# Loads of head 0's operands move from the sync engine to GpSimd, in a four-layer transformer kernel

**Profiler page.** The page is one execution under the profiler, slowest core; times in us unless marked ns, Lnnn a source line. Parts: engine busy times, 40 slices in busy tenths (PEclk is TensorE's granted clock), DMA queues, the critical chain, the costliest instruction groups (busy, mean ns, idle before and its releaser), DMA issues. The chain is left out here.

```text
span 1724.2 us, 41013 instructions
## 1 busy us (share of the span) xinstructions
PE 1575.8 (91%) x14986; PEld 806.4 (47%) x14986; DVE 1386.4 (80%) x2941; ACT 1190.6 (69%) x2469; POOL 791.5 (46%) x605
## 2 busy tenths in 40 slices
PE   6499999999999999977999998999999989789887
PEld 4122222223322223243777775667776755444454
DVE  6689999999999999746999996689999969444355
ACT  6168888888888888864887885268887843555521
POOL 1331211111222214247888893288888835644301
PEclk9579999999999999987999999999999999999999
DMA  5203111000000000121223222322242222000001
GB/s 176 64 19 130 34 34 40 20 20 20 20 21 20 20 21 20 30 65 39 56 61 84 56 58 50 95 50 57 55 98 60 53 59 74 1 1 2 1 16 34
DMA packets 124655, 79.10 MB, mean 46 GB/s; under 512 B 50656, under 2 KB 111354, under 8 KB 124202
## 3 DMA queue, kind: packets, MB, share of 16 engines
q1 hardware_dynamic: 123258, 75.76, 16.6%
q10 hardware_dynamic: 1200, 0.73, 0.2%
HBM read 42.56 MB, written 16.79 MB: 34 GB/s over the span
## 5 line engine op out<-in xcount | busy, mean ns | idle before, releaser
L1201 DVE TENSOR_REDUCE hd_top<-hd_pX 128x1 f32<-128x512 f32 x1024 | 624.2, 682 | 41.7 <-PE hd_pX L1037 41.5
L1169 ACT ACTIVATE hd_E<-hd_pS 128x1024 f32<-128x1024 f32 x512 | 524.5, 1025 | 84.2 <-PE hd_pS L1053 62.4
L1037 PE MATMUL hd_pX<-l_K,l_Q 48*128 48x512 bf16 x1024 | 343.6, 397 | 27.2 <-PEq L469 22.4
L1070 PE MATMUL hd_pO<-hd_E,l_V 128*32 128x256 f32 x4096 | 328.5, 393 | 18.2 <-ACT hd_O L1144 18.2
L1053 PE MATMUL hd_pS<-l_Q,l_K 50*128 50x512 bf16 x1024 | 311.5, 385 | 2.3 <-DMA l_Q<-hd_negp 1.4
L981 POOL TENSOR_TENSOR hd_inv<-hd_OS,hd_minus 128x16 f32<-128x16 f32 x31 | 90.1, 2907 | 439.7 <-ACT hd_OS L1157 427.1
L1915 POOL TENSOR_TENSOR w_inv<-w_ss,w_mhalf 128x16 f32<-128x16 f32 x64 | 186.4, 2913 | 0.0
L1809 ACT ACTIVATE w_pS<-w_pS,w_nb 128x128 f32<-128x128 f32 x512 | 178.4, 364 | 7.0 <-DVE w_nb L2001 5.2
L1904 POOL TENSOR_TENSOR w_C<-w_C,w_N 128x1024 f32<-128x1024 f32 x64 | 151.2, 2362 | 62.0 <-DVE w_N L1975 61.9
L1070 PEld LDWEIGHTS hd_pO<-hd_E,l_V 128*32 128x32 f32 x4096 | 81.9, 108 | 172.7 <-issue 124.3
L1053 PEld LDWEIGHTS hd_pS<-l_Q,l_K 50*128 50x128 bf16 x1024 | 59.0, 94 | 197.9 <-issue 185.5
(11 more groups left out here) (291 smaller groups left out, 2785.0 us busy)
## 6 DMA issues: line engine op xcount, KB each, us to landing
w_VA<-w_V SPq DMA_DIRECT2D x127, 128.0 KB, 2.3
l_Q<-q_parts SPq DMA_DIRECT2D x183, 32.0 KB
l_K<-k_parts SPq DMA_DIRECT2D x171, 32.0 KB
m<-early_rows SPq DMA_DIRECT2D x64, 64.0 KB, 1.7
f_H<-m SPq DMA_DIRECT2D x32, 128.0 KB, 2.6
f_X<-m SPq DMA_DIRECT2D x16, 256.0 KB, 3.1
q_parts<-pj_ptq SPq DMA_DIRECT2D x8, 384.0 KB, 3.3
k_parts<-pj_ptk SPq DMA_DIRECT2D x8, 384.0 KB, 3.9
```

Source lines behind the costliest of these rows:

```text
L1037: nc.tensor.matmul(px[:, :], Q[m.j][rows, m.z, b, t * P:(t + 1) * P], K[m.j][rows, b, k * 512:(k + 1) * 512], start=True, stop=True).then_ ...
L1070: last = nc.tensor.matmul(pO[VW * b:VW * b + VW, cols], V[n.j][:, b * NT + g, :], E[g % SLOTS][:, b, cols], start=(g == 0 and half == 0), ...
L1169: nc.scalar.activation(E[g % SLOTS][:, 2 * k:2 * k + 2, :], pS[k][:, :, :], ACT.Exp).then_inc(exped[k], 1)
L1201: nc.vector.tensor_reduce(top2[m.z][:, ROW_ORDER[q], k:k + 1], pX[slot][:, :], AX.X, ALU.max).then_inc(topped, 1)
```

**Starting point.**

| what | value |
|---|---|
| time, median of 3 runs (lowest to highest) | 1727.46 us (1723.37 to 1727.94) |
| the profiled execution's own time / its span | 1726.01 us / 1724.2 us |
| mean granted TensorE clock over the span | 0.961 |
| busy share of the span: TensorE, VectorE, ScalarE, GpSimd | 91%, 80%, 69%, 46% |
| projection stage, 0 to 63.40 us: TensorE, VectorE, ScalarE, GpSimd busy | 30.07, 34.08, 29.21, 7.29 us |
| the same stage: mean busy share of the 16 DMA engines | 0.49 |

**Reference program.**

```python
# embedding: (4, 1024, 128), HEADS = 16, HDIM = 8
q = split_heads(embedding @ Wq + bq)
k = split_heads(embedding @ Wk + bk)
v = split_heads(embedding @ Wv + bv)
scores = jnp.einsum('bhqd,bhkd->bhqk', q, k) / sqrt(HDIM)
attn = softmax(scores, axis=-1)
av = jnp.einsum('bhqk,bhkd->bhqd', attn, v)
out = av.transpose(0, 2, 1, 3).reshape(b, s, e) @ Wo + bo
```

**Change tried.** GpSimd, which issued no DMA before, now waits for the landed stores and issues the loads of batches 0 to 2, except the queries of batch 2, which stay with the sync engine. Of the last batch, the first chunk (chunk 6) also goes over DRAM: its queries on the sync engine, its keys on GpSimd. Only the last chunk (7) goes directly from SBUF, three bands of q and three of k on the sync engine, the other three of each on ScalarE's queue. That makes 18 loads on GpSimd, 6 loads and 6 direct transfers on the sync engine, and 6 direct transfers on ScalarE, in place of 18, 15 and 9 on two queues. Head 0 still needs all of them before the barrier.

```diff
@@ -456,7 +456,7 @@
         zeroed = s.sem("zeroed")
         bias_scaled = s.sem("bias_scaled")
         cleared = s.sem("cleared")
-        first_in = s.sem("first_in")
+        first_in, batch_in = s.sem("first_in"), s.sem("batch_in")
         x_in = s.sems("x_in")
         x_turned = s.sem("x_turned")
         xt_ready = s.sem("xt_ready")
@@ -469,24 +469,30 @@
         with nc.Block() as block:
             RUNS = [(0, 3), (3, 2), (5, 1)]
 
-            def keys_of(eng, b):
+            def keys_of(eng, b, signal, cols=slice(0, S)):
 
                 for part, (band, n) in enumerate(RUNS):
                     first = GROUP_ROWS * (b // GB) + band * HD
-                    of_head = k_parts[part:part + 1, 0:HD, b * S:(b + 1) * S].broadcast_to([n, HD, S])
-                    eng.dma_start(K[0][first:first + n * HD, b % GB, :], of_head).then_inc(first_in, 16)
-
-            def queries_of(eng, b):
+                    of_head = k_parts[part:part + 1, 0:HD, b * S + cols.start:b * S + cols.stop]
+                    eng.dma_start(K[0][first:first + n * HD, b % GB, cols], of_head.broadcast_to([n, HD, cols.stop - cols.start]))\
+                        .then_inc(signal, 16)
+
+            def queries_of(eng, b, signal, halves=slice(0, 2)):
 
                 for band, n in RUNS:
                     first = GROUP_ROWS * (b // GB) + band * HD
-                    of_head = q_parts[0:n, 0:HD, :].rearrange("a r (z b t) -> a r z b t", z=2, b=B)[:, :, :, b, :]
-                    eng.dma_start(Q[0][first:first + n * HD, :, b % GB, :], of_head).then_inc(first_in, 16)
-
-            def last_batch(eng, n, c, bands):
-
+                    of_head = q_parts[0:n, 0:HD, :].rearrange("a r (z b t) -> a r z b t", z=2, b=B)[:, :, halves, b, :]
+                    eng.dma_start(Q[0][first:first + n * HD, halves, b % GB, :], of_head).then_inc(signal, 16)
+
+            def landed(eng, n, c):
+                for j in range(2):
+                    if c - (c - j) % 2 >= 0:
+                        eng.wait_ge(stored[n][j], 16 * ((c - (c - j) % 2) // 2 + 1))
+
+            def last_chunk(eng, n, bands):
+
+                c, j = CHUNKS - 1, 1
                 eng.wait_ge(split[n], c + 1)
-                j = c % 2
                 for band in bands:
                     first = GROUP_ROWS * (GROUPS - 1) + band * HD
                     part = PART_PAIRS[band][0 if n == "q" else 1]
@@ -510,10 +516,6 @@
                     sp.wait_ge(split[n], c + 1)
                     sp.dma_start(dst.rearrange("a p t -> p a t")[:, :, place * CH:(place + 1) * CH], PT[n][:, c % 2])\
                         .then_inc(stored[n][c % 2], 16)
-
-                def landed(n, c):
-                    for j in range(2):
-                        sp.wait_ge(stored[n][j], 16 * (c // 2 + 1))
 
                 kept.load_ident(sp, a)
                 load(0)
@@ -524,25 +526,24 @@
                 load(2)
                 load(3)
                 sp.wait_ge(cleared, 2)
-                for c in range(CHUNKS):
-                    b = (c - 1) // 2
+                for c in range(CHUNKS - 1):
                     store("q", c)
-                    if c == CHUNKS - 1:
-                        last_batch(sp, "q", c, ALL)
                     store("k", c)
                     if c + 4 < CHUNKS:
                         load(c + 4)
-                    if c % 2 and b < BATCHES:
-                        landed("k", c)
-                        keys_of(sp, b)
-                    if c % 2 == 0 and c > 0:
-                        landed("q", c - 1)
-                        queries_of(sp, b)
-                last_batch(sp, "q", CHUNKS - 2, ALL)
-                last_batch(sp, "k", CHUNKS - 1, ALL[:3])
+                    if c == CHUNKS - 3:
+                        landed(sp, "q", c)
+                        queries_of(sp, BATCHES - 1, first_in)
+                landed(sp, "q", CHUNKS - 2)
+                queries_of(sp, B - 1, first_in, slice(0, 1))
+                store("q", CHUNKS - 1)
+                last_chunk(sp, "q", ALL[:3])
+                store("k", CHUNKS - 1)
+                last_chunk(sp, "k", ALL[:3])
                 for n in "qk":
-                    landed(n, CHUNKS - 1)
-                sp.wait_ge(first_in, 16 * (2 * len(RUNS) * BATCHES + 4 * len(PART_PAIRS)))
+                    landed(sp, n, CHUNKS - 1)
+                sp.wait_ge(first_in, 16 * (2 * len(RUNS) + 2 * len(PART_PAIRS)))
+                sp.wait_ge(batch_in, 16 * (2 * len(RUNS) * B - 2 * len(RUNS)))
                 sp.wait_ge(zeroed, 16 * len(zero_rows))
 
             @block.tensor
@@ -615,8 +616,8 @@
                         take_turned(c + 2)
                 act.wait_ge(v_in, 16 * 2)
                 act.wait_ge(cleared, 2)
-                last_batch(act, "k", CHUNKS - 2, ALL)
-                last_batch(act, "k", CHUNKS - 1, ALL[3:])
+                last_chunk(act, "q", ALL[3:])
+                last_chunk(act, "k", ALL[3:])
 
             @block.vector
             def _(dve):
@@ -640,9 +641,18 @@
             def _(pool):
                 for j in range(2):
                     nc.gpsimd.memset(K[j][:, :, :], 1.0)
-                    nc.gpsimd.memset(Q[j][:, :, :, :], 0.0).then_inc(cleared, 2)
+                    nc.gpsimd.memset(Q[j][:, :, :, :], 0.0).then_inc(cleared, 1)
                     if j == 0:
                         pool.wait_ge(kept.dve_step, kept.FIRST_ANGLES)
+                pool.wait_ge(cleared, 2)
+                for b in range(BATCHES):
+                    landed(pool, "k", 2 * b + 1)
+                    keys_of(pool, b, batch_in)
+                    if b + 1 < BATCHES:
+                        landed(pool, "q", 2 * b + 1)
+                        queries_of(pool, b, batch_in)
+                landed(pool, "k", CHUNKS - 2)
+                keys_of(pool, B - 1, batch_in, slice(0, CH))
 
 
 
```

**Effect.** The edit saved 0.77% of the run time.

| what | before | after |
|---|---|---|
| time, median (lowest to highest) | 1727.45 us (1723.37 to 1727.94, 4 runs) | 1713.56 us (1711.24 to 1714.72, 4 runs) |
| ratio, with 95% interval | | 0.9923 (0.9904 to 0.9942) |
| span of the profiled execution / its own time | 1724.2 / 1726.01 us | 1712.1 / 1714.17 us |
| first matmul of the heads | 63.40 us | 51.33 us |
| from there to the end of the span | 1660.8 us | 1660.8 us |

The kernel is faster, by 13.9 us between the medians; by the interval of the ratio it is between 10 and 17 us, and the two profiled spans differ by 12.1. All of these 12.1 us lie before the first matmul of the heads, which comes 12.07 us earlier; behind it the two executions take the same time to a tenth of a microsecond.

What follows compares the result with a forecast made beforehand. The prediction took the projection to be bound by the sync engine, not arithmetic: heads at 51.6 instead of 63.40 us save 11.8, less 2 for later landing stores leaves about 9.8, giving 1718 us, 8 times in 10 between 1712 and 1727.

Steps and rivals of the forecast that it cites:

- the projection is bound by the sync engine, whose stores stood behind waits: Projection stage: chunk 2's q, split at 20.60 us, is stored only at 23.67; last split at 47.60 instead of about 41.7.
- the sync engine's chain still ends last, with the heads at 51.6 us: Before the heads: sync engine's last issue at 49.4 us, plus 2.15 us to the heads' start; 11.8 us saved.
- 2 us are to be taken off for stores that land later in denser traffic: Projection stage: 2 us subtracted from the 11.8 us saved, for later landing stores, leaving about 9.8 us.
- the 41.7 that was worked out: Last split's end without buffer stalls: 20.60 us plus 5 chunks at 3.83, plus about 1.9 for k.
- GpSimd's issues hide unless they cost 2.2 us each: Projection stage: 18 issues from about 22 us take 17.6 us and hide; at 2.2 us each they eat the whole gain.
- The dearer case: GpSimd issues at 2.6 us each run from 22 to 68.8 us, heads start at 71; slower overall had chance 0.10.
- everything behind the barrier shifts as it is: From the heads on: everything moves earlier unchanged, so about 9.8 us of saving remain in the total time.

**Why the prediction was right.**

The forecast was 1718 us, 9.8 us saved, with a range of 1712 to 1727. The measured median is 1713.56 us, 13.9 us saved, and 12.1 us by the two profiled spans.

**The main cause.** The heads start 12.07 us earlier (63.40 to 51.33 us), because the sync engine no longer waits for landed keys ahead of the next stores, and because fewer issues stand in its row behind the last split, VectorE's cutting of the last chunk's k into three parts. The last split ends 3.97 us earlier (47.60 to 43.63), and from it to the heads' first matmul it is 7.70 us instead of 15.80. With GpSimd's loads alone (the last batch's transfers as before) the heads start 7.70 us earlier and the kernel took 1717.72 us. With the last batch's transfers alone (chunk 6 over DRAM, chunk 7 directly on two queues, every load left on the sync engine) they start 2.32 us earlier and it took 1723.9 us. The kernel before took 1726.09 us in the round of these runs.

**That the projection is bound by the sync engine, whose stores stood behind waits: right.** Before, its queue waited 8.6 us for landed keys, and ScalarE 5.7 us for buffers whose stores were late. With the last batch's transfers changed and every load left on the sync engine, but issued one chunk later so that the data had landed, the last split ended at 44.10 us and the kernel took 1719.62 us. So 6.54 us of the earlier start of the heads (63.40 to 56.86) come without GpSimd; 4.22 of them (3.76 if both are counted from the split of chunk 2's q) are the later issue of the loads, for with the same loads in the old order the heads started at 61.08. The Trainium skill ("DMA: Bandwidth & Descriptors", section "Issuing engines are not separate DMA queues") says that issuing from several engines saves only the time on the sequencer, usually small beside the transfer. By that rule the move would save at most the 11.51 us that the sync engine had spent on issuing the 15 loads from DRAM that moved, as far as they lay on the path (an estimate, from the trace before). That trace shows another cost that the rule leaves out, the waits in front of the issues, 8.6 us on the queue that also had to store.

**That the sync engine's chain still ends last, with the heads at 51.6 us: right, the closeness partly by luck.** It was worked out as chunk 5's landed q, three loads, chunk 6's landed q, three half loads (of chunk 6's queries), two stores and six direct transfers (from SBUF to SBUF). Measured, the heads start at 51.33. When the remaining six loads were moved to GpSimd too, they started at 48.65, which shows that this chain was the last. That the forecast came within 0.3 us is partly luck, for its terms missed both ways: chunk 5's q was split 1.5 us later than put (33.63 instead of 32.1), and the two stores and six direct transfers took 5.6 us where 4.8 had been put. In return two stores landed after 2.98 and 2.92 us where 3.3 had been put, the three loads took 2.33 and the half loads 1.95 where 2.93 each had been put, and the last step, from the last issue to the matmul, took 1.83 instead of 2.15.

**That 2 us are to be taken off for stores that land later in denser traffic: the step that failed.** The DMA engines were busier, 0.61 of the stage instead of 0.49, but the stores landed sooner: the median for q was 2.9 us instead of 3.3, for k 3.2 instead of 3.9. The last split did end 1.9 us later than the 41.7 that was worked out, but not because stores landed late: VectorE's two idle times on the way, 0.93 and 0.46 us, lead back through ScalarE to TensorE's matmuls. Of the 1.5 us at chunk 5's q, 0.66 were there at chunk 2's q (split at 21.26 instead of 20.60), before GpSimd issued its first load at 22.99. The rest came with a load of tokens: TensorE turns chunk 6's before it projects chunk 5, and waited for them.

```profile
19.19 0.66 PE L557 MATMUL pj_pT<-kept_ident,pj_X 128*128 128x128 f32 x4 [0.24 <-DMA pj_X<-in_L_attn_embedding_dram]
...
23.62 0.49 SPq L511 DMA_DIRECT2D pj_X<-in_L_attn_embedding_dram  x1
...
28.38 0.65 PE L557 MATMUL pj_pT<-kept_ident,pj_X 128*128 128x128 f32 x4 [2.07 <-DMA pj_X<-in_L_attn_embedding_dram]
```

The buffer for these tokens was free at 19.85, when chunk 4's had been turned, but their load stood behind chunk 2's stores in the sync engine's row and was issued at 23.62: the same kind of cost, still in the kernel. The granted TensorE clock fell with the wait, from 1.00 (26.0 to 28.3 us) to 0.66 (28.3 to 33.3), and the pair of matmuls for chunk 5's k took 1.91 us, where most took 1.02. What an earlier load would give was not tested. Without the deduction the forecast would have been 1715.7 us.

**That GpSimd's issues hide unless they cost 2.2 us each: right that they hide.** They took 0.64 us each, against 0.66 for a direct transfer and 0.98 for a load of queries on the sync engine before, and the last of them ended 4.35 us before the sync engine's. The dearer case, 2.6 us each with a time of 1735 us, did not come, and no run tested the bound of 2.2.

**That everything behind the barrier shifts as it is: right.** From the heads' first matmul to the end of the span it is 1660.8 us in both. In the traces of the four other kernels it is 1658.3 to 1660.9, so an agreement to a tenth is partly chance.

The median difference of 13.9 us is 1.8 above what the two traces show; the interval of the ratio (10 to 17 us) holds both. Against the 1726.09 us of the kernel before in its 14 later runs it would be 12.5; which is nearer was not settled.

**What to carry to other kernels.**

Look at which queue waits for what, and what stands behind that wait: a load that must wait for its store to land does not belong on the queue that issues the next store. Either an engine with nothing else to do takes it, or it is issued one step later, when the wait costs nothing; with the last batch's transfers, that reordering gave about half of the gain here. Before a stage's barrier, count the issues on the longest queue behind the last arithmetic at 0.65 to 1 us each: here that row set when the next stage began, 1.8 to 2.4 us behind its last issue in the six traces.

**What the runs showed of the hardware.**

GpSimd issued small strided loads as fast as the sync engine: 613 ns for keys and 694 ns for queries in the changed kernel, where the sync engine had taken 0.64 to 0.70 and 0.87 to 0.98 us before. They count as GpSimd's busy time (its busy total rose from 791.5 to 803.4 us), while issues on ScalarE do not (29.2 us and 51 instructions in the stage, before and after, with nine issues of direct transfers and with six), so a page's busy share reads differently for the same work. The Trainium skill ("SBUF — State Buffer", section "SBUF: two separate sides") says that descriptors of GpSimd's DMAs can't be written while VectorE runs certain copies. No run here shows a loss by that: the groups of three issues on GpSimd took 1.67 to 2.07 us, and the twelve casts from 19 us on took 0.43 us in the changed kernel. Only where GpSimd had all 24 loads did two of these casts, both while it was issuing, last 0.54 and 0.48 us, while others beside its issues kept 0.43:

```profile
37.84 0.54 DVE L629 CAST pj_ptk<-pj_R 128x512 bf16<-128x512 f32 x1
...
41.78 0.48 DVE L629 CAST pj_ptk<-pj_R 128x512 bf16<-128x512 f32 x1
```
